# First image tiles requested at launch, pooled between the parts of the weight preparation, and a third pair's pooling moved

## The diff under test

- The first three tiles are requested by ScalarE's queue at its start: tile 0 at once, tiles 1 and 2 when the weights are in. Tiles 3 to 6 are requested by SyncE's queue as pooling frees their slots, tile 3 ahead of the store of `Vp`, tiles 4 to 6 behind it.
- VectorE pools tile 0 before it waits for the weights, tile 1 before it waits for the store of `Vp`, tile 2 after `Gc`, tile 3 after `L`.
- The product that gives `M`, and its copies, leave the preparation and become an operation `fuse` in the list, at the slot of the end of the second pair; the consumers wait for it (`su_act`, 3).
- In the prologue's list, group 1's first pair is pooled from `end + 9` at a pace of 0.95, the second from `end + 29` at 0.65. `turning` follows the rounds instead of standing at `end + 60`. The third pair is pooled in the opening at a pace of 0.24.

```diff
+SETUP_TILES = 4
 def prologue():
-    ops = [("load", 0)]
     front = []
+    pieces = TILES * PIECES
     for m in range(GRP // PAIR):
-        front += pooling(0, m, steadily(TILES * PIECES * m, 1))
-    end = TILES * PIECES * GRP // PAIR + 3
+        for slot, op in pooling(0, m, steadily(pieces * m, 1)):
+            if op[0] not in ("pool", "fetch") or (op[0] == "pool" and TILES * m + op[3] >= SETUP_TILES) \
+                    or (op[0] == "fetch" and TILES * m + op[3] >= SETUP_TILES):
+                front.append((slot, op))
+    front.append((2 * pieces + 2, ("fuse", 0)))
+    end = pieces * GRP // PAIR + 3
     first, at = routing(0, end)
     front += first + [(at + 0.5 * r, ("choose", 0, r)) for r in range(ROUNDS)]
     front += choosing(0, at + 0.5 * ROUNDS + 1)
-    for m in range(AHEAD):
-        front += pooling(1, m, steadily(end + 6 + 0.75 * TILES * PIECES * m, 0.75))
-    front += turning(0, end + 60)
-    return ops + in_order(front) + sum(opening(0, False), [])
+    front += pooling(1, 0, steadily(end + 9, 0.95))
+    front += pooling(1, 1, steadily(end + 29, 0.65))
+    plan = [in_order(front + turning(0, at + 0.5 * ROUNDS + 3))] + opening(0, False)
+    for slot, op in in_slots(pooling(1, 2, steadily(1, 0.24))):
+        plan[min(slot, len(plan) - 1)].append(op)
+    return sum(plan, [])
...
 # SyncE, after the weights' loads
+            sp.wait_ge(pooled, 1)
+            sp.dma_start(xt[:, 0, :], x_tile(0, NX)).then_inc(x_in[0], 16)
             sp.wait_ge(su_act, 2)
             sp.dma_start(G[C:2 * C, :], Vp).then_inc(su_dma, 16)
+            for t in range(NX + 1, NX + SETUP_TILES):
+                sp.wait_ge(pooled, t - NX + 1)
+                sp.dma_start(xt[:, t % NX, :], x_tile(0, t)).then_inc(x_in[t % NX], 16)
...
 # TensorE: out of the preparation, into an operation (with banks[n3] for misc_ps[n3])
-            pe.wait_ge(su_dve, 7)
-            for n3 in range(3):
...
-            mm.then_inc(su_pe, 1)
-            pe.wait_ge(su_act, 3)
+            def fuse(at, G_, dg):
+                for n3 in range(3):
+                    w = F1 // 3
+                    o = banks[n3][0:U, 0:w]
+                    for c in range(2):
+                        pe.matmul(o, L[:, c, :, :].rearrange("p e z -> p (e z)"), w1T[:, c, w * n3:w * n3 + w],
+                                  start=(c == 0), stop=False)
+                    mm = pe.matmul(o, const("last", 1), b1_in[:, w * n3:w * n3 + w], start=False, stop=True)
+                mm.then_inc(su_pe, 1)
 # TensorE, in hidden and in project
+                if at.section == "pro":
+                    pe.wait_ge(su_act, 3)
...
 # ScalarE
+            act.dma_start(xt[:, 0, :], x_tile(0, 0)).then_inc(x_in[0], 16)
+            act.wait_ge(w_in, 16 * W_LOADS)
+            for t in range(1, NX):
+                act.dma_start(xt[:, t, :], x_tile(0, t)).then_inc(x_in[t], 16)
...
+            def fuse(at, G_, dg):
+                act.wait_ge(su_pe, 10)
+                for n3 in range(3):
+                    w = F1 // 3
+                    last = act.copy(M[:, w * n3:w * n3 + w], banks[n3][0:U, 0:w])
+                last.then_inc(su_act, 1)
...
 # VectorE: the helpers (pool and the others) now stand ahead of the preparation, their text unchanged
             dve.wait_ge(zeroed_dve, 2)
+            first = At("first", 0)
+            for p in range(PIECES):
+                pool(first, 0, 0, 0, 0, p)
             dve.wait_ge(w_in, 16 * W_LOADS)
...
             dve.memset(peaks[:, :, :, :], 0.0).then_inc(su_dve, 1)
+            for p in range(PIECES):
+                pool(first, 0, 0, 0, 1, p)
             dve.wait_ge(su_dma, 16)
...
             dve.tensor_scalar(Gc, G, mean[:, 1:2], None, ALU.subtract).then_inc(su_dve, 1)
+            for p in range(PIECES):
+                pool(first, 0, 0, 0, 2, p)
             dve.wait_ge(su_pe, 5)
...
             last.then_inc(su_dve, 1)
+            for p in range(PIECES):
+                pool(first, 0, 0, 1, 0, p)
             dve.wait_ge(su_pe, 9)
```

More of the change, by code:

```diff
@@ L399, in bass_vit_tower @@
     sections = {"pro": prologue(), "loop": body(True, True), "pen": body(False, True), "last": body(False, False)}
+    sections["first"] = []
     rings = {s: plan_ring(ops) for s, ops in sections.items()}
@@ L584, in __init__ @@
                 self.place, self.per = rings[section]
-                before = {"pro": [], "loop": ["pro"], "pen": ["pro"], "last": ["pro", "pen"]}[section]
-                self.turns = {"pro": 0, "loop": g, "pen": NG - 2, "last": NG - 2}[section]
+                before = {"first": [], "pro": [], "loop": ["pro"], "pen": ["pro"], "last": ["pro", "pen"]}[section]
+                self.turns = {"first": 0, "pro": 0, "loop": g, "pen": NG - 2, "last": NG - 2}[section]
                 self.base = [sum(rings[s][1][k] for s in before) for k in range(MISC)]
@@ L613, in run, with x_tile @@
             walk("last", NG - 1)
+        def x_tile(G_, t):
+            first_plane = (G_ * (GRP // PAIR) + t // TILES) * PAIR * C + (t % TILES) * PLANES
+            return x.rearrange("b c (i k) w -> (b c i) (k w)", k=PATCH)[bass.ds(first_plane * GRID, PP), :]
         def settled(eng):
@@ L1005, in fc2 @@
                     mm.then_inc(misc_full[slot], 1)
-            run(pe, {"planes": planes, "tok": tok, "norm1_turn": norm1_turn, "norm1_key": norm1_key,
+            run(pe, {"fuse": fuse, "planes": planes, "tok": tok, "norm1_turn": norm1_turn, "norm1_key": norm1_key,
                      "first_max": first_max, "shift1_turn": shift1_turn, "shift1_key": shift1_key,
@@ L1039, in ring @@
                 return misc_ps[slot], misc_free[slot]
[L1041 to L1050, removed]
             def fetch(at, G_, dg, m, t):
@@ L1055, in fetch @@
                 over, n_ = divmod(n_ + NX, TILES * GRP // PAIR)
-                load_tile(G_ + over, n_)
+                act.dma_start(xt[:, n_ % NX, :], x_tile(G_ + over, n_)).then_inc(x_in[n_ % NX], 16)
             def planes(at, G_, dg, m):
@@ L1167, in norm_back @@
                 evac(onT[0:DC, :, :].rearrange("p a b -> p (a b)"), ps[0:DC, 0:2 * T], free, onT_ready, n_ + 1)
-            run(act, {"load": load, "fetch": fetch, "planes": planes, "norm1_turn": norm1_turn,
+            run(act, {"fuse": fuse, "fetch": fetch, "planes": planes, "norm1_turn": norm1_turn,
                       "norm1_key": norm1_key, "shift1_turn": shift1_turn, "shift1_key": shift1_key,
@@ L1178, in _ @@
         def _(dve):
[L1179 to L1234, removed]
-                dve.tensor_scalar(G4[:, j, :], banks[3][:, 128:128 + D], const("col4")[:, j:j + 1], None,
-                                  ALU.mult)
@@ L1237, in _ @@
-            dve.tensor_tensor(WI[:, 0:24], banks[0][0:24, 128:152], const("mask2", 24), ALU.mult)
-            dve.tensor_copy(WI[:, 24:48], ident[0:24, 0:24]).then_inc(su_dve, 1)
             def ring(at, *key):
@@ L1487, in fc2 @@
                     dve.sem_inc(free, 1)
+            dve.memset(qs[:, :, :, :], 0.0)
+            dve.memset(vals[:, :, :, :, :], 1.0)
+            dve.memset(z_tok[:, :, :, :], 0.0)
+            dve.memset(a_tok[:, :, :, :], 0.0).then_inc(zeroed_dve, 1)
+            dve.wait_ge(zeroed_dve, 1)
+            dve.memset(a_tok[:, :, :, 12:14], 1.0)
+            dve.memset(zs[:, :, :], 1.0)
+            dve.memset(A_rep[:, :, :], 0.0)
+            dve.memset(S_rep[:, :], 0.0)
+            dve.memset(onT[DC:DC + 1, :, :], 1.0).then_inc(zeroed_dve, 1)
@@ new lines, in _, with done @@
+            dve.wait_ge(zeroed_dve, 2)
+            first = At("first", 0)
+            for p in range(PIECES):
+                pool(first, 0, 0, 0, 0, p)
+            dve.wait_ge(w_in, 16 * W_LOADS)
+            dve.wait_ge(cst_in, 16)
+            k = 2
+            def done(ins):
+                nonlocal k
+                k += 1
+                ins.then_inc(zeroed_dve, 1)
+                dve.wait_ge(zeroed_dve, k)
+            done(dve.tensor_reduce(mean[0:C, 0:1], cw_in[:, :], AX.X, ALU.add))
@@ new lines, in _ @@
+            done(dve.tensor_scalar(mean[0:C, 1:2], mean[0:C, 0:1], 1.0 / D, None, ALU.mult))
+            dve.tensor_scalar(cwc[:, :], cw_in[:, :], mean[0:C, 1:2], None, ALU.subtract).then_inc(su_dve, 1)
+            dve.tensor_tensor(w2_sum, w2_in[:, 0:2, :], w2_in[:, 2:4, :], ALU.add).then_inc(su_dve, 1)
+            dve.tensor_tensor(b2_in[:, 2, :], b2_in[:, 0, :], b2_in[:, 1, :], ALU.add).then_inc(su_dve, 1)
+            dve.memset(peaks[:, :, :, :], 0.0).then_inc(su_dve, 1)
+            for p in range(PIECES):
+                pool(first, 0, 0, 0, 1, p)
@@ new lines, in _ @@
+            dve.wait_ge(su_dma, 16)
+            done(dve.tensor_reduce(mean[:, 0:1], G, AX.X, ALU.add))
+            done(dve.tensor_scalar(mean[:, 1:2], mean[:, 0:1], 1.0 / D, None, ALU.mult))
+            dve.tensor_scalar(Gc, G, mean[:, 1:2], None, ALU.subtract).then_inc(su_dve, 1)
+            for p in range(PIECES):
+                pool(first, 0, 0, 0, 2, p)
```

(29 more changed lines are left out.)

## The program it belongs to

```python
pooled = x.reshape(Bb, Cc, n, K, n, K).sum(axis=(3, 5))
h = jnp.einsum('bcij,ce->bije', pooled, channel_weights).reshape(Bb, n * n, EMBED)
h = h + attention(layernorm(h))                     # softmax(Q K^T / sqrt(192)) V
y = layernorm(h) * gamma1 + beta1
probs = jax.nn.softmax(router_logits, axis=-1)
gate, idx = jax.lax.top_k(jnp.swapaxes(probs, 1, 2), cap)   # cap = 98 of 196
h1 = jnp.einsum('becd,fd->becf', dispatch(y) * in_mask, w1) + b1
x_mlp, (q, k, v) = gelu(h1[..., :768]), split(h1[..., 768:])
x_attn = softmax(q k^T / 4) v                       # 12 heads of 16
o = jnp.einsum('becf,of->beco', dispatch([x_mlp, x_attn]), w2) + b2
out = h + combine(o * out_mask, gate)
```

## The kernel as it stood

| What | Before |
|---|---|
| median of 3 runs | 1903.08 us |
| profiled execution, own time | 1902.53 us |
| its span | 1900.7 us |
| TensorE busy | 1550.7 us (82%) |
| VectorE busy | 1214.3 us (64%) |
| ScalarE busy | 845.2 us (44%) |
| GpSimd busy | 249.7 us (13%) |
| mean DMA rate over the span | 115 GB/s |
| median from issue to landing of one x tile | 9.1 us |

### Its profile

The page is one execution under the profiler, slowest core; times in us unless marked ns, Lnnn a source line. Parts: engine busy times, 40 slices in busy tenths (PEclk is TensorE's granted clock), DMA queues, the critical chain, the costliest instruction groups (busy, mean ns, idle before and its releaser), DMA issues.

```text
span 1900.7 us, 38783 instructions
## 1 busy us (share of the span) xinstructions
PE 1550.7 (82%) x12434; PEld 1269.1 (67%) x12434; DVE 1214.3 (64%) x2822; ACT 845.2 (44%) x1934; POOL 249.7 (13%) x318
## 2 busy tenths in 40 slices
PE   4215298989799888989889888998889899989998
PEld 2004176868677676867667676877668687878786
DVE  3466657874678557885568746885578847573553
ACT  1001064534445444544445444544445455545663
POOL 2002101110022001220012100220011100210000
PEclk8556589989799889998789988998789998999999
DMA  3897636625557156643567256562566353212230
GB/s 75 212 247 191 162 67 153 165 72 131 114 137 171 33 136 140 151 119 74 127 147 170 54 136 144 134 143 44 128 149 165 83 116 75 42 27 39 52 59 14
DMA packets 161084, 218.51 MB, mean 115 GB/s; under 512 B 135099, under 2 KB 149605, under 8 KB 150118
## 3 DMA queue, kind: packets, MB, share of 16 engines
q10 hardware_dynamic: 12288, 154.15, 30.8%
q1 hardware_dynamic: 148582, 61.68, 18.1%
HBM read 186.57 MB, written 28.90 MB: 113 GB/s over the span
## 4 chain that ended last, share of the span: by engine, by line
PE 35%; issue 31%; DVE 21%; DMA 5%; POOL 3%; ACT 2%; DVEq 1%; SPq 1%; ACTq 0%; POOLq 0%
DVE psums L1264 7%; PE bank L1002 5%; DVE peaks L1456 5%; PE bank L909 5%; PE bank L971 4%; DMA xt<-in_x_dram 4%; PE bank L919 3%; PE bank L937 3%; PE bank L956 2%; PE bank L835 2%; PE bank L819 2%; DVE rows L1400 2%; POOL var L1519 2%; DVE top L1395 1%; PE bank L980 1%
## 5 line engine op out<-in xcount | busy, mean ns | idle before, releaser
L1456 DVE TENSOR_REDUCE peaks<-bank 98x2 f32<-98x392 f32 x768 | 425.9, 563 | 232.8 <-PE bank L937 206.2
L1152 ACT ACTIVATE Pb<-bank 98x392 f32<-98x392 f32 x768 | 374.6, 497 | 304.3 <-PE bank L956 251.8
L1264 DVE TENSOR_REDUCE psums<-xt 112x2 f32<-112x512 f32 x672 | 430.5, 679 | 69.0 <-DMA xt<-in_x_dram 46.0
L937 PE MATMUL bank<-ks,qs 96*98 96x196 f16 x1536 | 273.5, 266 | 95.7 <-DMA ks<-qk_scratch 37.6
L1002 PE MATMUL bank<-w2T,hid 128*98 128x192 f32 x1536 | 298.4, 332 | 0.0
L937 PEld LDWEIGHTS bank<-ks,qs 96*98 96x98 f16 x1536 | 170.0, 130 | 182.3 <-issue 118.3
L956 PE MATMUL bank<-qs,ks 97*98 97x196 f16 x1536 | 274.3, 264 | 1.1 <-ACT Pb L1152 0.5
L1002 PEld LDWEIGHTS bank<-w2T,hid 128*98 128x98 f32 x1536 | 238.0, 169 | 1.1
L971 PE MATMUL bank<-Pb,vals 98*32 98x196 f32 x3072 | 183.6, 360 | 12.3 <-ACT Pb L1152 12.3
L956 PEld LDWEIGHTS bank<-qs,ks 97*98 97x98 f16 x1536 | 172.9, 134 | 11.0 <-issue 5.2
L1445 DVE TENSOR_TENSOR qk<-bank,qk 96x392 f16<-96x392 f32 x128 | 71.8, 561 | 143.5 <-ACT qk L1139 136.0
(11 more groups left out here) (181 smaller groups left out, 1766.3 us busy)
## 6 DMA issues: line engine op xcount, KB each, us to landing
xt<-in_x_dram ACTq DMA_DIRECT2D x96, 1568.0 KB, 9.1
qk_scratch<-qk SPq DMA_DIRECT2D x64, 294.0 KB, 3.9
qs<-qk_scratch SPq DMA_DIRECT2D x192, 73.5 KB, 3.3
ks<-qk_scratch SPq DMA_DIRECT2D x192, 73.5 KB, 3.5
out_dram<-fin SPq DMA_DIRECT2D x64, 147.0 KB
qs<-shiftT SPq DMA_DIRECT2D x128, 2.3 KB
hid<-in_L_ffn_w_dram SPq DMA_DIRECT2D x1, 1440.0 KB
hid<-in_L_ffn_w_dram SPq DMA_DIRECT2D x1, 960.0 KB
```

The lines of the kernel that those rows point to most:

```text
L937: mm = pe.matmul(peak_ps[s][0:HT, T * q:T * q + T], qs[0:KS, i % NSTACK, h, HT * q:HT * q + HT], ks[0:KS, i % NSTACK, h, :], start=True, s ...
L1152: act.activation(Pb[:, (H * i + h) % NP, :, :].rearrange("p a b -> p (a b)"), score_ps[s][0:HT, 0:2 * T], ACT.Exp, scale=float(DH) ** -0.5 ...
L1264: last = dve.tensor_reduce(psums[:, m % 2, t, 2 * p:2 * p + 2], v[:, 2 * p:2 * p + 2, :, :], AX.XY, ALU.add)
L1456: dve.tensor_reduce(peaks[:, h // 6, :, h % 6], peak_ps[s][0:HT, 0:2 * T].rearrange("p (q k) -> p q k", q=2), AX.X, ALU.max, negate=True). ...
```

## Measured

The edit saved 1.5% of the run time.

The kernel went from a median of 1903.43 us (4 runs, 1897.13 to 1909.72) to 1874.37 us (4 runs, 1864.65 to 1883.80): ratio 0.985, 95% interval 0.9803 to 0.9897, so 29 us faster (20 to 37 by the interval) where 38 were forecast. The time lies inside the forecast range of 1850 to 1884 us. The profiled execution took 1867.55 us, with a span of 1865.8 us, near the lower end of the four. A later series of the unchanged whole gave 1878.83 us against 1903.86 us, again 0.985.

The account below looks back on a forecast made before the run. The prediction took x transfers to bound the start, idle during weight preparation, then full. Its terms, 28 + 13 + 3 - 6 = 38 us, gave 1903 - 38 = 1865 us, range 1850 to 1884; faster 0.94.

Parts of the forecast that it names:

- The x tiles fill the idle transfers of the preparation: At the start, 21.0 to 55.7 us: tiles put into the transfers' gap gain 28 us of 34.7.
- The ceiling of 34.7 us: Weight preparation: the whole gap without transfers, 21.0 to 55.7 us, as the gain if filled without holes.
- The preparation starts about 4 us late: At the start: tile 0 shares the weights' 21 us, DMA share 0.68 already, delaying the preparation about 4 us.
- The fused product stands ahead of the third pair's fetches: ScalarE's queue: the fused weight product, moved out of the preparation, precedes those fetches in order; some 5 us of hole.
- The store of the folded values waits behind tile 3 on its queue: Preparation, strongest opposing case: store delays it, opening pooling starves TensorE; gains 20, losses 25 us, about 1908 us; slower 0.02.
- Third pair out of the way of the first projection: Behind the first rounds: next group's third pair no longer pooled before the first projection; 13 us of 16.8 gained.
- six slices fewer ahead of the rounds: Ahead of the first rounds: six fewer slices there give 3 us.
- The 11.3 us that the prediction took from the chain as a pause: Between first rounds and first projection: 11.3 of the 16.8 us of third-pair pooling counted as a pause.
- The opening gives back 6 us: Opening: the third pair's 21 slices, some 13 us, move in; in-order waits there cost about 6 us.
- The body is unchanged: After the opening: the rest of the kernel stays as before, with no gain or loss counted.

## Review

### Why the prediction was nearly right, and which term was off

The measured outcome is a gain of 29 us (1903.4 to 1874.4 us, and 25 us in a second series), where 38 us were forecast. It has two causes. Requesting and pooling the first tiles during the weight preparation, alone, took the kernel from 1899.6 to 1883.7 us, 16 us (11 to 33 by the interval). Moving the pooling of group 1 out of the rounds and its third pair into the opening, alone, took it to 1886.5 us, 13 us (8 to 33). At the first `fin` sum, GpSimd's first output sum in the opening, they bring 17.4 and 12.9 us, together about the 28.9 us of the whole in its second series. The gain stayed under the forecast above all because the x tiles gained 21 us and not 28: the change itself made two stretches of 10.6 and 13 us in which the transfers all but stood still.

- *The x tiles fill the idle transfers of the preparation, 28 of 34.7 us.* The mechanism was right, and the size is the term that missed. The last pooled slice of group 0 ended 26.4 us earlier in the first trace, but 21.0 us earlier in the second one of the same kernel (140.2 to 119.2 us) and 20.8 us earlier with this half of the change alone; the two latter have the fused weight product at 15.0 us, as it took in all traces but the first. The ceiling of 34.7 us was too low as well: with both gaps reduced (below) the slice ended 37.9 us earlier than before. The first 21 us had room that the prediction did not count; they carried 226 GB/s instead of 168, 1.2 MB more, which is some 5 us at the 252 GB/s of before (an estimate from these rates).
- *The preparation starts about 4 us late because tile 0 shares the transfers.* Right: VectorE's first step behind the weights starts at 25.5 us instead of 21.2.
- *The fused product stands ahead of the third pair's fetches and makes a hole of some 5 us.* Right in kind, too small: the transfers stood still for 6 us where the product took 8.7 us, and for 13 us where it took 15.0. What held the next fetch in the end was not ScalarE but VectorE: the fetch was issued at 89.5 us, 1.8 us after ScalarE's copies, when the next tile was pooled. VectorE had stood in order for 10.4 us (16.7 us in the second trace) at a token copy of 0.26 us, whose matmuls were queued on TensorE behind the product. With the product placed behind those matmuls, and its copies behind the next fetches, the last slice came 9 us earlier (119.2 to 110.1 us).
- *Not in the prediction at all: the second bias.* The change puts this 768-byte transfer behind tiles on SyncE's queue. It was issued 20 us later and took 8.5 us instead of 1.7, and TensorE waited for it ahead of the first planes, although the bias is needed only in the second product. TensorE, then VectorE's in-order token copy, then the slots of x, then the transfers stood still, 10.6 us. With the wait moved to the first hidden product, and the weight product moved too, the last slice came at 102.3 us, 17 us earlier than with the whole change as it is, and the kernel took 1859.5 us against 1878.8 in the same series. The forecast 28 us were there to be had: with the product moved alone the slice already came 30.2 us earlier than before (140.2 to 110.1 us).
  The Trainium skill says on its page "DMA: Bandwidth & Descriptors", section "Queues, rings and completion order", that each DMA engine takes the descriptors of a ring in their order. The trace agrees: from 54.0 to 62.5 us only SyncE's queue moved x tiles, and the 768 bytes behind them took 8.5 us, against 1.7 us with nothing ahead of them. What they would have taken on another queue no run shows.
- *The store of the folded values waits behind tile 3 on its queue and holds the whole preparation* was the prediction's strongest way to a loss. The store took 4.8 us instead of 2.0, but not behind tile 3. It was issued at 38.0 us, and from 31 to 42 us its own queue, SyncE's (q1), moved next to nothing, while ScalarE's (q10) moved x tiles (packets, MB, share of the 16 engines):

```profile
q10 hardware_dynamic: 209, 2.55, 87.1%
q1 hardware_dynamic: 22, 0.01, 0.3%
```

  So a small transfer was slow beside the tiles of another queue too. VectorE pooled tile 1 meanwhile and stood only 1.1 us for the store, so it held the preparation little.
- *Third pair out of the way of the first projection, 13 us, and six slices fewer ahead of the rounds, 3 us.* The sum was right, in part by luck, since its split was not. From the last slice to ScalarE's first `qk` cast, in the first projection, 96.3 us became 80.8, and 80.2 in the second trace. Of the 15.5 us, 4.8 lie ahead of the rounds (3 forecast), 4.1 in the rounds (18.2 to 14.1 us, with eight slices among them before and none after) and 6.6 behind them (13 forecast for these two). The 11.3 us that the prediction took from the chain as a pause were not idle: VectorE did its last rounds in them, the selection behind these, and slices.
- *The opening gives back 6 us.* From the first `qk` cast to the first `fin` sum the kernel before took 59.3 us and the kernels with the third pair there 63.5 to 67.5, so 4 to 8 us. With the old list and only the early tiles it took 62.3, so a part of this is spread between executions.
- *The body is unchanged.* Right, with 1604.8 us before and 1605.6 to 1623.2 us in the others. With such a spread, executions of the whole change lay 23 us apart (1869.4 to 1891.9 us in the second series).

With the product at 15.0 us the sum is 21.0 + 16.1 - 8.2 = 28.9 us at the first `fin` sum of the second series (295.87 - 266.93), against the forecast 28 + 16 - 6 = 38 us. In the first trace it is 26.4 + 15.5 - 4.3 = 37.6 us, which looks like the forecast come true. That was luck: this execution had the short product of 8.7 us, and its 1867.6 us lie 7 us under the median.

### What to carry to other kernels

When large loads are moved forward on a queue, list every small transfer that now stands behind them and every engine that waits for one; here 768 bytes cost TensorE 6.8 us and the transfers 10.6 us. Put the wait for such a transfer near its first use rather than at the end of a setup block. Another queue for it is not shown to be a remedy: a store of 9 KB with only another queue's tiles in transfer still took 4.8 us instead of 2.0. Where engines run in list order, a long operation without urgency belongs behind the short ones that others wait for: the same 15 us product, one place later and with its copies behind the next fetches, let group 0 end 9 us earlier.

### What the hardware showed that was not expected

- The fused weight product in the same place took 8.7 us in one execution and 15.0 in another, its 96x448 matmuls 619 or 984 ns. In the first the granted clock rose from 0.50 (1.2 GHz) to 1.00 (2.4 GHz) between 75 and 85 us, while the product ran, and was down to 0.57 in the mean from 85 to 90 us; in the second it stayed at 0.50. From 60 us up to it TensorE had done the same work in both, 2.99 us of matmuls from 60.0 to 70.6 us. So one profiled execution gave group 0 an end 5.4 us earlier than its twin.
- In the kernel with the bias wait and the product both moved, the record shows a granted clock of 1.00 from 65 to 88 us, yet the matmuls took 984 ns, as at 0.50 elsewhere. For this stretch the durations are what counts. The Trainium skill warns of this on its page "TensorE: Matmul & The Clock Gate", section "Seeing it yourself": the clock-gate events in a trace have been seen to be unreliable. This trace agrees.
- The x tiles came at 252 GB/s before the change and, in the kernels with the early tiles of which the last stretch of group 0 is shown above, at 253 to 279 GB/s, with the same transfers. Why the rate differs between executions stays open.
